# Depthwise convolution, mix and residual on eight cores: the first two images stacked by halves, a third buffer for the split image, other leads

**Profile.** How to read it: one execution, slowest core, us unless ns; L and a number is a source line. 1 busy time by engine, 2 the same in 40 slices (tenths; PEclk the granted TensorE clock), 3 DMA queues, 4 the chain that set the end, 5 groups by cost and what they waited for, 6 DMA issues and landing times.

```text
span 245.6 us, 9656 instructions; the slowest of 8 cores (238.6 to 245.6 us)
## 1 busy us (share of the span) xinstructions
PE 206.4 (84%) x4108; PEld 163.9 (67%) x4108; DVE 174.5 (71%) x414; ACT 161.1 (66%) x252; POOL 144.4 (59%) x185
## 2 busy tenths in 40 slices
PE   0350099975999999996999699999999999999991
PEld 0220047954699987873666478596979799968980
DVE  4799966987397978785878759586978565454553
ACT  8151718965489888785777669587888878823230
POOL 9388853766439694847475755748394949450000
PEclk9995559999899999999999999999999999999999
DMA  6998868199976999999989998989685849496324
GB/s 175 293 319 266 330 196 331 65 351 322 348 223 231 343 399 333 380 298 377 303 294 334 310 327 258 316 331 320 251 300 197 315 183 321 180 335 232 123 115 155
DMA packets 21498, 68.03 MB, mean 277 GB/s; under 512 B 6480, under 2 KB 7376, under 8 KB 21456
## 3 DMA queue, kind: packets, MB, share of 16 engines
q1 hardware_dynamic: 13776, 52.66, 61.8%
q0 software_dynamic: 7680, 14.75, 18.4%
HBM read 19.05 MB, written 18.87 MB: 154 GB/s over the span
## 4 chain that ended last, share of the span: by engine, by line
PE 76%; DMA 6%; DVE 6%; issue 5%; ACT 3%; POOL 2%; SPq 0%; DVEq 0%; POOLq 0%; ACTq 0%
PE y_ps L692 58%; PE out_ps L705 17%; DMA stacked<-split 4%; DMA images<-x 3%; ACT split L385 2%; DVE images L545 1%; DVE piece_stats L460 1%; DVE y_sb L538 1%; POOL stacked L255 1%; POOL split L343 1%; ACT xn_piece L379 1%; PE stat_ps L716 1%; DVE newton L492 1%; ACT y_sb L400 0%; PE stat_ps L724 0%
## 5 line engine op out<-in xcount | busy, mean ns | idle before, releaser
L692 PE MATMUL y_ps<-stacked,conv_w 128*32 128x480 f16 (+1 forms) x2880 | 177.1, 368 | 9.8 <-issue 8.3
L692 PEld LDWEIGHTS y_ps<-stacked,conv_w 128*32 128x32 f16 x2880 | 120.3, 98 | 38.2 <-issue 17.5
L343 POOL TENSOR_TENSOR split<-xn_piece,split 128x480 f16<-128x480 f32 (+1 forms) x75 | 77.6, 1042 | 64.9 <-ACT split L385 63.9
L538 DVE SCALAR_TENSOR_TENSOR y_sb<-y_ps,y_scale,y_sb 128x480 f16<-128x480 f32 (+1 forms) x80 | 55.7, 696 | 56.8 <-ACT y_sb L400 56.6
L400 ACT ACTIVATE y_sb<-y_ps,y_scale 128x480 f16<-128x480 f32 (+1 forms) x80 | 51.5, 644 | 62.9 <-PE y_ps L692 62.6
L705 PE MATMUL out_ps<-y_sb,mix_w 128*32 128x480 f16 (+1 forms) x960 | 77.1, 358 | 0.1
L385 ACT ACTIVATE split<-images,norm_bias,norm_scale 128x480 f16<-128x480 f32 (+1 forms) x80 | 60.1, 760 | 3.2 <-DVE norm_bias L502 3.2
L379 ACT ACTIVATE xn_piece<-images,norm_bias,norm_scale 128x480 f32<-128x480 f32 (+1 forms) x73 | 55.3, 760 | 0.0
L255 POOL DMA_DIRECT2D stacked<-split x96 | 52.1, 546 | 2.5 <-issue 0.4
L460 DVE BATCH_NORM_STATS2 piece_stats<-images 128x6 f32<-128x480 f32 (+1 forms) x80 | 49.4, 628 | 3.7 <-DMA images<-x 3.7
L705 PEld LDWEIGHTS out_ps<-y_sb,mix_w 128*32 128x32 f16 x960 | 46.1, 97 | 8.2 <-issue 0.7
(11 more groups left out here) (41 smaller groups left out, 44.0 us busy)
## 6 DMA issues: line engine op xcount, KB each, us to landing
stacked<-split SPq DMA_DIRECT2D x48, 299.8 KB, 4.3
stacked<-split POOLq DMA_DIRECT2D x96, 149.9 KB, 5.1
images<-x SPq DMA_DIRECT2D x15, 720.0 KB, 9.6
out<-images SPq DMA_DIRECT2D x15, 720.0 KB, 6.8
images<-x SPq DMA_DIRECT2D x15, 432.0 KB, 8.9
out<-images SPq DMA_DIRECT2D x15, 432.0 KB, 5.2
images<-x SPq DMA_DIRECT2D x2, 480.0 KB, 4.8
out<-images SPq DMA_DIRECT2D x4, 240.0 KB, 3.1
```

The lines of the kernel that those rows point to most:

```text
L343: nc.gpsimd.tensor_tensor(rows(split[:, m % NR, 1, :], at, ROWS[c]), xn(t).rearrange("p (r w) -> p r w", w=HW), rows(split[:, m % NR, 0, : ...
L538: nc.vector.scalar_tensor_tensor(y_sb[:, t % YS, 1, 0:n], y_ps[:, t % YR, 0:n], y_scale[:, 0:1], y_sb[:, t % YS, 0, 0:n], ALU.mult, ALU.su ...
L692: mm = nc.tensor.matmul(y_ps[WIDE * j:WIDE * (j + 1), t % YR, 0:ROWS[c] * HW], conv_w16[:, j, k, :], rows(stacked[:, m % ER, j, :], BASE + ...
```

**Old kernel.**

| what | value |
|---|---|
| device time of the profiled execution | 247.37 us |
| its span on the slowest core (core 5) | 245.6 us (cores: 238.6 to 245.6) |
| PE / DVE / ACT / POOL busy | 206.4 / 174.5 / 161.1 / 144.4 us |
| DMA moved | 68.03 MB, mean 277 GB/s |
| HBM read and written | 19.05 and 18.87 MB |
| chain that ended last | PE 76%, DMA 6%, DVE 6%, issue 5%, ACT 3%, POOL 2% |

**Reference program.**

```python
x: (128, 128, 48, 48) float32
v = (x - mean_g) / sqrt(var_g + 1e-5)        # 32 groups of 4 channels, per image
xc = v[:, :32]; xh, xv, xd1, xd2 = 24 channels each
yc = dwconv(xc, cen_tensor)                   # 3x3, depthwise
yh, yv = dwconv with 1x5 and 5x1              # depthwise lines
yd1, yd2 = dwconv with the two 5-tap diagonals
out_cen = cen2cen yc + par2cen (yh + yv) + dia2cen (yd1 + yd2)
out_dir[i] = cen2dir yc + dir2dir y_i         # i = h, v, d1, d2
out = x + concat(out_cen, out_dir)
```

**Patch.** The stack of images 0 and 1 is brought in by two halves (chunks 0 to 2, then 3 and 4), each with its own semaphore, all issued from SyncE, and the convolution of a chunk waits for its half. `split` holds three images. From image 2 on TensorE waits for a stack at the image's first chunk alone. The leads of normalisation and statistics come from two lists. In the head the low halves, the weight tables and the scaling of the mix's weights are shared out anew among VectorE, GpSimd and ScalarE; the statistics' matmuls stand in the middle of a convolution; there are 34 warm-up matmuls where there were 12; the mix's three products come in another order.

```diff
-NR, ER = 2, 3
+NR, ER = 3, 3
-NORM_FIRST, NORM_AHEAD = 10, 11
-STATS_AHEAD = 21
-LOAD_AHEAD = 27
-FIRST = 4
-WARM_UP = 12
+NORMALISED = [10, 10, 10, 12, 13, 15, 15, 17, 19, 20, 22, 24, 25, 25]
+NORM_AHEAD = 11
+MEASURED = [15, 15, 15, 18, 20, 22, 24, 25, 26, 27, 28, 29]
+STATS_AHEAD = 18
+LOAD_AHEAD = 22
+FIRST = 3
+LOADED = 5
+VECTOR_LOW = (0, 1, 3)
+POOL_XN = (2, 3, 5, 6, 10, 11)
+SCALAR_XN = (4, 7, 8, 9)
+WARM_UP = 34
+PIECES = [(0, 0), (1, 1), (2, 2), (3, 4)]

+            def stack_first(m, copy, h):
+                first, last = HALVES[h]
+                sp.wait_ge(stack_zeroed[m], ZEROED[m])
+                if copy < 2:
+                    sp.wait_ge(hi_made, NCH * m + last + 1)
+                else:
+                    for c in range(first, last + 1):
+                        wait_low(sp, NCH * m + c)
+                a, b = span(first, last)
+                b = min(b, SPAN)
+                sp.dma_start(stacked[copy:P - SLOTS + copy + 1:SLOTS, m, :, BASE + a:BASE + b],
+                             split[:, m, copy // 2, a:b]).then_inc(first_stacked[m][h], 16)

-            for m in (1, 2, 3):
+            for m in (1, 2):
                 for h in range(2):
                     load(m, h)
+            load(3, 0)
             for copy in range(COPIES):
-                stack_copy(sp, 0, copy, 0, stack_loaded[0])
-            load(4, 0)
-            load(4, 1)
-            for copy in range(COPIES):
-                stack_copy(sp, 1, copy, 0, stack_loaded[1])
+                stack_first(0, copy, 0)
+            for copy in range(2):
+                stack_first(0, copy, 1)
+            load(3, 1)
+            stack_first(0, 2, 1)
+            for h in range(2):
+                load(4, h)
+            for h in range(2):
+                for copy in range(COPIES):
+                    stack_first(1, copy, h)

 GpSimd, head
-            for t in range(ON_VECTOR, NCH):
+            for t in (2, 3):
                 first_normalise(t)
-            for t in range(ON_VECTOR, NCH):
+            for t in (2, 4):
                 low_part(t)
-            stack_rest(0)
+            pool.wait_ge(taps_made, 1)
+            for j in range(TILES):
+                weight_table(j)

 VectorE, head
             dve.wait_ge(norm_ready, 1)
+            for t in range(2):
+                first_normalise(t)
+                first_low_part(t)
+            first_low_part(3)
+            for c in range(NCH):
+                stats_piece(1, c)
             channel_stats(1)
-            for j in range(TILES):
-                weight_table(j)
+            mix_scales()

 TensorE
             def conv(t):
                 m, c = divmod(t, NCH)
-                wait_stacked(pe, m)
+                if m < 2:
+                    if c in (0, 2):
+                        pe.wait_ge(first_stacked[m][c // 2], 16 * COPIES)
+                elif c == 0:
+                    wait_stacked(pe, m)
                 wait(pe, y_lo_made, t + 1 - YR)
                 for k in range(PASSES):
+                    if k == PASSES // 2:
+                        statistics(t)
...
-                for k, (w, y) in enumerate(((0, 0), (1, 0), (0, 1))):
+                for k, (w, y) in enumerate(((0, 0), (0, 1), (1, 0))):
...
+            def statistics(t):
+                for m in range(2, B):
+                    if t == (1 if m == 2 else CHAIN_STEP[m] + 1):
+                        means(m)
+                    if t == (2 if m == 2 else CHAIN_STEP[m] + 2):
+                        variances(m)
```

More of the change, by code:

```diff
@@ L155, in build @@
         tables_loaded = sem("tables_loaded")
-        first_loaded = [sem(f"first_loaded{k}") for k in range(3)]
+        first_loaded = [sem(f"first_loaded{k}") for k in range(len(PIECES))]
         loaded = [[sem(f"loaded{s}_{h}") for h in range(2)] for s in range(XR)]
@@ L180, in build @@
         stack_loaded = [sem(f"stack_loaded{s}") for s in range(ER)]
+        first_stacked = [[sem(f"first_stacked{m}_{h}") for h in range(2)] for m in range(2)]
         rest_loaded = [sem(f"rest_loaded{s}") for s in range(ER)]
@@ L207, in wait_low, with across @@
         def wait_low(eng, t):
-            if t < ON_VECTOR:
-                eng.wait_ge(first_lo_made, t + 1)
+            if t in VECTOR_LOW:
+                eng.wait_ge(first_lo_made, VECTOR_LOW.index(t) + 1)
             else:
-                eng.wait_ge(lo_made, t + 1 - ON_VECTOR)
+                eng.wait_ge(lo_made, t + 1 - len([v for v in VECTOR_LOW if v < t]))
         def wait_stacked(eng, m):
-            for done, n in ((stack_loaded[m % ER], COPIES), (rest_loaded[m % ER], 2 * COPIES)):
-                eng.wait_ge(done, 16 * n * (m // ER + 1))
+            if m < 2:
+                for h in range(2):
+                    eng.wait_ge(first_stacked[m][h], 16 * COPIES)
+            else:
+                n = m // ER + (1 if m % ER == 2 else 0)
+                eng.wait_ge(stack_loaded[m % ER], 16 * COPIES * n)
+                eng.wait_ge(rest_loaded[m % ER], 16 * 2 * COPIES * n)
         def normalised(t):
-            return min(T, t + NORM_AHEAD, NORM_FIRST + (t if t > 1 else 0) + max(0, t - 2 * NCH - 2) // 2)
+            return NORMALISED[t] if t < len(NORMALISED) else min(T, t + NORM_AHEAD)
         def measured(t):
[L225 to L233, removed]
+            return MEASURED[t] if t < len(MEASURED) else min(T, t + STATS_AHEAD)
+        CHAIN_STEP = [min([t for t in range(T) if measured(t + 1) >= NCH * (m + 1)]) for m in range(B)]
         def normalised_step(m):
             return min(t for t in range(-1, T) if normalised(t + 1) >= NCH * (m + 1))
+        def across(ap, n):
+            return bass.AP(tensor=ap.tensor, offset=ap.offset, ap=list(ap.ap) + [[0, n]])
         def mixed_by(t):
@@ L276, in store @@
                 sp.dma_start(half(out_d[m, :, :], h), half(images[:, m % XR, :], h)).then_inc(stored[m % XR][h], 16)
-            for k, (first, last) in enumerate(((0, 1), (2, 3), (4, 4))):
+            def stack_first(m, copy, h):
[3 more added lines that the diff above has]
+                    sp.wait_ge(hi_made, NCH * m + last + 1)
+                else:
+                    for c in range(first, last + 1):
[4 more added lines that the diff above has]
+                             split[:, m, copy // 2, a:b]).then_inc(first_stacked[m][h], 16)
@@ L279, in _ @@
+            for k, (first, last) in enumerate(PIECES):
                 a, b = ROW0[first] * HW, (ROW0[last] + ROWS[last]) * HW
                 sp.dma_start(images[:, 0, a:b], x_d[0, :, a:b]).then_inc(first_loaded[k], 16)
-                if k == 1:
-                    sp.dma_start(tables[:, :], tables_in).then_inc(tables_loaded, 16)
-            for m in (1, 2, 3):
+            sp.dma_start(tables[:, :], tables_in).then_inc(tables_loaded, 16)
+            for m in (1, 2):
                 for h in range(2):
@@ L292, in _ @@
+            for h in range(2):
+                for copy in range(COPIES):
+                    stack_first(1, copy, h)
             for t in range(T + STORE_LAG):
                 for m in range(2, B):
-                    i = t - normalised_step(m) - 1
-                    if i == 0:
-                        for copy in range(2):
+                    if t == normalised_step(m) + 1:
+                        for copy in range(COPIES):
                             stack_copy(sp, m, copy, 0, stack_loaded[m % ER])
-                    if i == 1:
-                        stack_copy(sp, m, 2, 0, stack_loaded[m % ER])
@@ L303, in _ @@
                             store(m, h)
-                for m in range(FIRST + 1, B):
+                for m in range(LOADED, B):
                     for h in range(2):
@@ L337, in low_part @@
                 pool.wait_ge(hi_made, t + 1)
[L338 to L341, removed]
+                if t in POOL_XN:
+                    pool.wait_ge(first_xn_made, POOL_XN.index(t) + 1)
+                elif t in SCALAR_XN:
+                    pool.wait_ge(second_xn_made, SCALAR_XN.index(t) + 1)
                 at = ROW0[c] * PITCH
@@ L346, in low_part, with weight_table @@
                     rows(split[:, m % NR, 0, :], at, ROWS[c]), ALU.subtract).then_inc(lo_made, 1)
+            def weight_table(j):
+                diag = tables[:, T_DIAG:T_DIAG + WIDE]
+                diag = bass.AP(tensor=diag.tensor, offset=diag.offset, ap=[diag.ap[0], [0, PASSES], diag.ap[1]])
+                nc.gpsimd.tensor_tensor(conv_w16[:, j, :, :], diag, across(tap_part[:, j, :], WIDE),
+                                        ALU.mult).then_inc(weights_made, 1)
             def stack_rest(m):
@@ L354, in _ @@
                 pool.wait_ge(stack_zeroed[e], ZEROED[e])
-            for t in range(ON_VECTOR, NCH):
+            for t in (2, 3):
                 first_normalise(t)
-            for t in range(ON_VECTOR, NCH):
+            for t in (2, 4):
                 low_part(t)
-            stack_rest(0)
-            for t in range(NCH, ON_POOL):
```

(79 more changed lines are left out.)

71 lines of the change are left out of this document (17 added, 54 removed).

**Outcome.** Change in run time: -3.0%.

The changed kernel takes 238.91 us (median of 4 runs, 237.98 to 240.37) against 246.25 us for the kernel before beside it; the ratio is 0.970 with a 95% interval of 0.960 to 0.980. That is 7.3 us less. The profiled execution took 240.37 us; its span on the slowest core (core 2) is 238.6 us, and the cores lie between 229.8 and 238.6 us.

The account below looks back on a forecast made before the run. TensorE was taken to bound the kernel once started, at 12.1 us an image. The terms summed as 245.5 - 8.5 - 2.5 - 3 + 2 = 233.5, rounded down to 232 us, 8 in 10 between 224 and 240.

Parts of the forecast that it names:

- two credits: Forecast savings of 2.5 us from sparing TensorE's low clock and 3 us of later stalls from a third split buffer.
- 1.5 us were rounded on: Whole kernel: the sum of 233.5 us was rounded down to 232 for half stacks that arrive sooner.
- The start: Kernel head: half stacks let the first convolution start at 22.5 us instead of 30.95, 8.5 us earlier.
- The clock: First convolution: the longer warm-up may spare TensorE's low clock, under which 52 matmuls took 5.39 us; about 2.5 us.
- The third buffer: At 40 to 50 us: a third split buffer lets stacks go out while DMA engines idle; 3 us of later stalls.
- The give-back: After the start: stacks land late at full DMA engines, and TensorE awaits image 2's statistics inside its second convolution; 2 us lost.
- Slower by held-back loads and weight tables: Images 1 to 4: late loads and low halves stop TensorE, its clock falls, 249 us; chance of slower 0.07.

**Why the kernel is 3% faster, and why the prediction had the way and nearly twice the size.**

The main cause of the gain is the earlier start. The first convolution starts at 22.8 us and not at 31.2 (mean of the cores), because image 0's stack comes by halves and is issued ahead of 1.6 MB of loads. With the loads put ahead of the stack again the start is at 27.6 us and the kernel takes 242.4 us; with both halves awaited again, 26.5 and 242.3; with both undone, 29.1 and 245.4, at a ratio of 0.996 (0.992 to 1.000) to the kernel before. The halves alone bring 1.5 us of start, the order alone 2.6, the two together 6.3: a half is worth most if it lands early. The remaining 2.1 us of start no run isolates.

The gain is 7.3 us and not the forecast 13.5 because two credits, 5.5 us for the clock and for a third buffer, brought nothing that the runs show, and because 1.5 us were rounded on. Behind the start, 4.3 us are lost by the end of image 3 and 3.2 come back by the end of the kernel: 8.4 - 4.3 + 3.2 = 7.3.

The loss of 4.3 us is not the price of the earlier start. From the first convolution to the end of image 3 the changed kernel takes 57.4 us (80.2 - 22.8), the kernel before 53.1, its low clock included. With the start put back to 26.5, 27.6 and 29.1 us this stretch takes 57.6, 57.1 and 57.9 us: the other parts of the change cost it, whenever they start. What they meet is full DMA engines. Leaving out most of the stores of images 0 and 1, 2.3 MB, brings image 3's end from 80.2 to 75.6 us and the time to 234.3. Those stores are issued from 42.5 to 64.4 us, beside image 2's stack and later loads, with the DMA engines at 0.91 of their time from 40 to 80 us on core 0. Without them the slowest of GpSimd's copies of image 2's stack lands 7.2 us after its issue and not 9.3, and TensorE's wait there falls from 2.35 to 0.27 us. The kernel before was not run without these stores, so how much it would gain by that is open. The Trainium skill, "DMA: Bandwidth & Descriptors", section "Issuing engines are not separate DMA queues", says that DMAs started by different engines run on the same 16 DMA engines and interleave; the trace agrees, since the stores left out are SyncE's and the copy that then lands sooner is GpSimd's.

Which part of the change runs into this is argued and not shown. The largest piece is image 3, which takes 15.3 us where it took 12.0 (12.3 without the stores). There VectorE waits 1.7 to 4.0 us for the load of image 7 on all eight cores, and TensorE behind it; in the kernel before it waits for no load after the start. The new lists issue a load 4 chunks ahead of its statistics (22 - 18), the old ones 6 (27 - 21): on core 0 that load had 19.5 us before and 11.8 now. No run gave the lists their old lead back.

Point by point:

- The start. Forecast: 8.5 us earlier, at 22.5 us. Measured: 8.4 us, at 22.8. Right, and by the reason given, though it takes both the halves and the order of the loads. That it is right to 0.3 us is in part luck: the first copy, forecast to find its high halves near 15 us, is issued at 16.4, and image 1's statistics, which the forecast does not name, are ready only as the half stack lands.
- The clock. Forecast: 2.5 us from the longer warm-up. The matmuls did get faster, 2.89 us for 52 where there were 5.39, but the term was worth about nothing: with 12 warm-up matmuls the first 52 take 5.17 us again (granted clock 0.74 from 23 to 31 us on core 0, so part of that at 1.2 GHz), image 0 ends 0.2 us later, and the kernel takes 238.5 us against 238.9. The second convolution waits for image 2's statistics in its middle, 1.2 us on core 0 at the higher clock, and other waits follow. The Trainium skill, "TensorE: Matmul & The Clock Gate", section "What's actually happening", says that the slow clock is the default and that activity releases it; the trace agrees: after 4.36 us without matmuls the same work took 5.17 us, and right behind the long warm-up 2.89.
- The third buffer. Forecast: 3 us, since stacks could go out while the DMA engines idle. The idle stretch is used (0.93 from 40 to 50 us where it was 0.60, mean of the cores), but not through the buffer: with two buffers that stretch stands at 0.97 and the kernel takes 237.4 us.
- The give-back. Forecast: 2 us, since an earlier start meets stacks that land late and since TensorE waits for statistics inside the second convolution. Measured: 4.3 us by the end of image 3, or 1.1 net of what came back. The places were named rightly, the reason was not: the loss is there with a late start too. Nor do the places add up: with most of the statistics of images 2 to 5 left out image 1 ends 2.5 us sooner and image 3 only 0.3; with the statistics of images 3 and 4 a chunk later image 0 ends 1.7 us sooner and image 3 only 0.4. These two kernels take 237.1 and 239.0 us.
- The later images. From image 3 to image 15 the changed kernel takes 148.0 us (228.2 - 80.2), the kernel before 150.8, and 2.8 us come back. No run isolates this. Two split buffers keep it (146.8 us), and so does the late start (146.1), so it is neither the third buffer nor the start; the leads, the loads' order later on and the single wait for a stack were not tried by themselves.
- Slower by held-back loads and weight tables, forecast as the strongest way to 249 us: TensorE did stop at images 1 to 3, for 8.8 us in all on core 0 where it had stopped for 5.3 before, and its granted clock did fall to 0.83 in stretches of 10 us on six of the eight cores. By an estimate that is 1.7 us of its work for such a stretch (0.17 of 10 us), far from 249 us.

So the sum of -12 us, rounded to a time of 232, had a start that is right, two credits (5.5 us) that were worth nothing, and a debit of 2 us, where 4.3 were lost, not for the reason given, and 3.2 came back unforeseen.

**What to carry to other kernels.**

When a head is shortened, check the lists of the lead along with it: a load that had 19.5 us to land before its first use had 11.8 us in the changed kernel and was late, beside DMA engines at nine tenths of their time. Before a loss is put down to an earlier start, undo the start and look whether the loss goes; here it stayed. Credits at one spot of an in-order engine (a warmer clock, less work for a producer) do not add up with each other while a later arrival fixes the next point; ask of each what the next wait would be without it. Splitting a transfer so that work can start on its half pays most together with an order of issue that lets the half land first.

**What the runs showed that I had not expected.**

- TensorE stops in the middle of a chunk's matmuls, most often of a convolution, where the program has no wait, for 0.3 to 2.8 us at a time. The changed kernel, core 2:

```profile
90.97 1.87 PE L718 MATMUL y_ps<-stacked,conv_w 128*32 128x480 f16 x29
...
94.47 0.59 PE L718 MATMUL y_ps<-stacked,conv_w 128*32 128x480 f16 x6 [1.63 <-issue]
```

The profile names no releaser. After 90 us such stops (each idle of over 0.25 us with no whole convolution behind it) sum to 7.3 us on core 2, the slowest, and to 0.5 us on core 5, the one that ended first (238.6 and 229.8 us). They make much of the difference between these two cores, and the kernel before has them as well (2.6 to 5.8 us on each core). Their cause was not tried.

- Leaving out 2.3 MB of 68 MB, some 7 us of the DMA engines by an estimate from 330 GB/s, was worth 4.6 us of the time; no other edit to the changed kernel gained over 2 us.
